# Values in one piece, and the low quarter of each maximum one step later

## What was changed

Four things. In the attention a step's product with V is one piece of 512 columns in every step (before, a piece of 128 and one of 384 with a product between them in three steps of four). A maximum step's low quarter (`L2`) is computed at the start of the next step, beside that step's first quarter (`H1`); the gain product (`D1`) and the second quarter (`H2`) stand before V, and ScalarE takes the gain between the two exponentials of the next step. Each of the four products has a bank of its own kind instead of a rotation (low quarters of the first 16 steps in a bank apart). In the expert slots, VectorE does one instruction for clip and multiply, then the low quarter of the slot before, the copy of y, rotary work, and the first and second quarters; TensorE transposes the next slot's rows ahead of gate/up.

```diff
-            def first_step(n):
-                v, k = n // STEPS, n % STEPS
...
-                pe.wait_ge(mx_taken, taken(v, 3 * k))
...
+            def product(n, item):
+                v, k = n // STEPS, n % STEPS
+                half = (slice(STACK, P), slice(0, STACK), slice(STACK, P), slice(0, STACK))[item]
+                keys = (slice(0, QUART), slice(QUART, HALF), slice(QUART, HALF), slice(0, QUART))[item]
+                j, rows = k // QT, slice(k % QT * P, (k % QT + 1) * P)
+                mm(product_bank(n, item).rearrange("p (c n) -> p c n", c=2), qs[v % 4][half, j, rows], ka[v // 2 % 2][half, :, keys],
+                   start=True, stop=True).then_inc(mx_scored, 1)
+            def first_step(n):                       # TensorE, in an expert slot, after gate_up(t)
+                if n % STEPS == 0:
+                    pe.wait_ge(q_loaded[n // STEPS], 64)
+                if n:
+                    pe.wait_ge(mx_taken, taken(n - 1, L2))
+                for item in (H1, D1, H2, L2):
+                    product(n, item)
...
             for t in range(SLOTS):                   # VectorE
-                if t >= 2:
-                    take_y(t - 2, (t - 2) % 4, t % 2, 16 * ((t - 2) // 4) if t >= 6 else None)
                 expert(t, t % 2)
+                for n in shared_with(t - 1):
+                    first_low(n)
+                if t >= 1:
+                    take_y(t - 1, (t - 1) % 4, (t - 1) % 2, 16 * ((t - 1) // 4) if t >= 5 else None)
...
                 for n in shared_with(t):
                     first_max(n)
...
             def expert(t, i):                        # VectorE
                 dve.wait_ge(silu_ready, t + 1)
-                nc.vector.tensor_scalar(act_g[i], act_g[i], CLAMP, -CLAMP, ALU.min, ALU.max).then_inc(clip_done, 1)
-                dve.wait_ge(clip_done, t + 1)
                 if t >= 2:
                     dve.wait_ge(y_ready, t - 1)
-                nc.vector.tensor_tensor(act_h[i], gu_ps[i][:, F:2 * F], act_g[i], ALU.mult).then_inc(act_ready, 1)
+                nc.vector.scalar_tensor_tensor(act_h[i], act_g[i], CLAMP, gu_ps[i][:, F:2 * F],
+                                               ALU.min, ALU.mult).then_inc(act_ready, 1)
...
             def group(g, p, last):                   # TensorE, one attention step
...
+                        if 2 * STEPS < n <= MAXIMA:
+                            pe.wait_ge(gain_ready, n)
+                            product(n - 1, L2)
                         if not last:
-                            score_first(u + 2, ahead, 1 - p, kt)
+                            pe.wait_ge(mx_taken, taken(n - 1, H1))
+                            product(n, H1)
...
-                        if kt % QT < QT - 1 and not last:
-                            scores(2 * p + h, h, p, kt + 1, s + 1, 0)
-                            values_between(2 * p + h, h, p, kt, s, u, (u + 2, ahead, 1 - p, kt))
-                            continue
                         for j in range(2):
-                                scores(2 * p + h, h, p, kt + 1, s + 1, j, free)
+                                scores(2 * p + h, h, p, kt + 1, s + 1, j)
...
                         if not last:
-                            score_second(u + 2, ahead, 1 - p, kt, True)
+                            pe.wait_ge(mx_taken, taken(n - 1, L2))
+                            product(n, D1)
+                            product(n, H2)
...
                         values(p, kt, s, u)
```

More of the change, by code:

```diff
@@ L219, in build @@
         mx_ps = [half_bank(4), half_bank(5), half_bank(6)]
-        first_mx_ps = mx_ps + [half_bank(1)]
         o_ps = half_bank(7)
-        wo_ps = mx_ps
+        wo_ps = mx_ps[1:] + mx_ps[:1]
         def side(o, s):
@@ L248, in build @@
         cos_done = sem("cos_done")
+        vector_cos_done = sem("vector_cos_done")
         sin_done = sem("sin_done")
@@ L271, in build @@
         silu_ready = sem("silu_ready")
-        clip_done = sem("clip_done")
         act_ready = sem("act_ready")
@@ L312, in build @@
         AHEAD = 2
-        PART_SLOTS = (1, 3, 5, 7, 9, 11, 14, 17, 20, 23, 26, 29)
+        PART_SLOTS = (1, 3, 5, 7, 9, 11, 13, 15, 19, 24, 29, 34)
         KEYS_LOAD, FIRST_LOAD, SECOND_LOAD = 11, 12, 16
@@ L349, in out_tiles, with product_bank, scored, taken @@
             return (range(0, KT), range(KT, KT + QT), range(KT + QT, NT))[n]
[L351 to L361, removed]
+        H1, D1, H2, L2 = range(4)
+        MAXIMA = 2 * G * STEPS
+        def product_bank(n, item):
+            if item == L2 and n < 2 * STEPS:
+                return half_bank(1)
+            return mx_ps[(2, 0, 1, 0)[item]]
+        def scored(n, item):
+            return 4 * n + item + 1
+        def taken(n, item):
+            return 3 * n + {H1: 1, H2: 2, L2: 3}[item]
         def key_block(kt):
@@ L582, in _ @@
                 gather_rows(t)
-                if part_at(t - 4) is not None and part_at(t - 4) + AHEAD < NP:
-                    q = part_at(t - 4) + AHEAD
+                if part_at(t - 5) is not None and part_at(t - 5) + AHEAD < NP:
+                    q = part_at(t - 5) + AHEAD
                     if q >= 3:
@@ L704, in high_part, with take_gain @@
                 act.activation(rope_hi[n][:, :], rope_a[n][:, :], ACT.Copy).then_inc(hi_ready, 1)
-            def take_gain(v, k):
-                act.wait_ge(mx_scored, scored(v, 4 * k))
-                act.activation(gain[k % 2], max_bank(v, 4 * k), ACT.Relu).then_inc(gain_ready, 1)
+            def take_gain(n):
+                act.wait_ge(mx_scored, scored(n, D1))
+                act.activation(gain[n % 2], product_bank(n, D1), ACT.Relu).then_inc(gain_ready, 1)
             def first_gains(steps):
                 for n in steps:
-                    take_gain(n // STEPS, n % STEPS)
+                    take_gain(n)
             def expert(t, i, last=False, beside=()):
-                act.wait_ge(gu_ready, t + 1)
-                act.activation(act_g[i], gu_ps[i][:, 0:F], ACT.Silu).then_inc(silu_ready, 1)
                 if not last:
@@ L722, in expert @@
                                    ACT.Copy).then_inc(rows_t_ready, 1)
+                act.wait_ge(gu_ready, t + 1)
+                act.activation(act_g[i], gu_ps[i][:, 0:F], ACT.Silu).then_inc(silu_ready, 1)
                 if t + 2 < SLOTS:
@@ L744, in _ @@
             store_y(SLOTS - 3, (SLOTS - 3) % 4)
[L746 to L760, removed]
+            for s in range(KT * 2 * G):
+                kt = s % KT
+                if s >= 2:
+                    act.wait_ge(products_done, s - 1)
+                for j in range(2):
+                    act.wait_ge(st_ready, 2 * s + j + 1)
+                    act.activation(probs[kt % 2][:, 2 * j:2 * j + 2, :].rearrange("p r q -> p (r q)"),
+                                   st_ps[j][:, :], ACT.Exp, scale=1.0 / math.sqrt(HD)).then_inc(exp_done, 1)
+                    n = 2 * STEPS + s - 1
+                    if j == 0 and 2 * STEPS <= n < MAXIMA:
+                        take_gain(n)
         @block.vector
@@ L890, in rope_sum @@
                     n, rows_q = (q - 1) % NB, part_rows(q - 1)
-                    dve.wait_ge(cos_done, q)
+                    by_vector = sum(vector_cos(o) for o in range(q))
+                    if vector_cos(q - 1):
+                        dve.wait_ge(vector_cos_done, by_vector)
+                    else:
+                        dve.wait_ge(cos_done, q - by_vector)
                     dve.wait_ge(sin_done, q)
@@ L903, in rope_sum, with rope_low_part @@
                                                 rope_a[n][0:rows_q, P:P + QUART], ALU.subtract).then_inc(rope_done, 1)
-            def rope_step(q):
+            def rope_low_part(q):
                 if 2 <= q <= NP + 1:
@@ L913, in rope_step, with rope_swap @@
                                             rope_hi[n][:, :].bitcast(F32), ALU.subtract).then_inc(lo_ready, 1)
+            def rope_swap(q):
                 if q < NP:
@@ L925, in rope_step @@
                         nc.vector.tensor_tensor(rope_a[n][0:rows_q, 0:HALF], projected(k, m)[0:rows_q, :],
-                                                cos_s[0:rows_q, k % 2 * HALF:(k % 2 + 1) * HALF], ALU.mult).then_inc(cos_done, 1)
+                                                cos_s[0:rows_q, k % 2 * HALF:(k % 2 + 1) * HALF], ALU.mult).then_inc(vector_cos_done, 1)
             dve.wait_ge(inverse_ready, 1)
@@ L934, in _ @@
             nc.vector.tensor_scalar(slot_ei[:, :], slot_e[:, :], float(E - 1), None, ALU.min).then_inc(experts_known, 1)
-            rope_step(0)
+            rope_swap(0)
             dve.wait_ge(gate_exp, 1)
@@ L939, in _, with take_first, take_high, take_low @@
             nc.vector.tensor_tensor(gate[:, 1, :], gate_t[:, 1, :], gate[:, 0, :], ALU.mult).then_inc(gates_ready, 1)
[L944 to L955, removed]
+            def take_first(n):
+                h, k = n // STEPS % 2, n % STEPS
```

(161 more changed lines are left out.)

## What the kernel has to compute

```python
xn = layernorm(x)                                        # x: (2, 1024, 256)
scores  = einsum('bhqd,bhkd->bhqk', Qr, Kr) / HEAD_DIM ** 0.5
weights = softmax(scores, axis=-1)                       # needs a maximum per query
out     = einsum('bhqk,bhkd->bhqd', weights, V_rep) @ W_o
for e in range(8):
    g = clip(silu(xn @ Wg[e]), -7.0, 7.0)
    moe = moe + ((g * (xn @ Wu[e])) @ Wd[e]) * w_e       # w_e is 0 where e is not chosen
return x + out + moe
```

## The kernel as it stood

| what | us |
|---|---|
| median of three runs | 531.8 |
| the profiled execution: its own time, its span | 535.31, 533.5 |
| TensorE, VectorE, ScalarE busy over the span | 509.2, 385.5, 408.0 |
| 110 to 160 (experts alone): TensorE busy of 50.00 | 45.71 |
| 160 to 213 (experts with maximum steps): TensorE, VectorE, ScalarE busy of 53.00 | 51.55, 37.26, 35.61 |
| 300 to 400 (attention): TensorE, VectorE, ScalarE busy of 100.00 | 99.13, 82.43, 95.57 |
| 230 to 470 (attention): maximum steps begun | 94 in 240 us |
| 230 to 470: mean of one exponential, of one gain on ScalarE | 1.024, 0.598 |

### One profiled run, no edit

How to read it: one execution, slowest core, us unless ns; L and a number is a source line. 1 busy time by engine, 2 the same in 40 slices (tenths; PEclk the granted TensorE clock), 3 DMA queues, 4 the chain that set the end, 5 groups by cost and what they waited for, 6 DMA issues and landing times.

```text
span 533.5 us, 11114 instructions
## 1 busy us (share of the span) xinstructions
PE 509.2 (95%) x4016; PEld 283.4 (53%) x4016; DVE 385.5 (72%) x907; ACT 408.0 (76%) x551; POOL 170.2 (32%) x214
## 2 busy tenths in 40 slices
PE   7999888889899989999999999999999999999997
PEld 7835777778788864444444444444434444344433
DVE  4684877679687657878878878888878878874123
ACT  2636655446456559999999999999999999998672
POOL 4005754445322100314264225424264134500000
PEclk9999999899899999999999999999999999999999
DMA  8981443664555312212222302303313302100101
GB/s 288 372 257 41 132 159 116 184 179 152 148 145 153 61 61 73 70 41 81 81 61 71 92 30 85 97 25 86 85 40 91 90 22 83 40 3 22 49 31 60
DMA packets 41429, 52.77 MB, mean 99 GB/s; under 512 B 9792, under 2 KB 27584, under 8 KB 41376
## 3 DMA queue, kind: packets, MB, share of 16 engines
q1 hardware_dynamic: 29152, 34.36, 21.6%
q0 software_dynamic: 3408, 9.31, 6.6%
q10 hardware_dynamic: 8816, 8.40, 4.8%
HBM read 36.18 MB, written 15.60 MB: 97 GB/s over the span
## 4 chain that ended last, share of the span: by engine, by line
PE 80%; DVE 12%; issue 4%; ACT 2%; DMA 1%; DVEq 0%; ACTq 0%
PE bank L1291 24%; PE bank L1281 11%; PE bank L1223 9%; PE bank L1165 8%; PE bank L1182 8%; PE bank L1233 5%; PE bank L1134 3%; PE bank L1328 3%; PE bank L1277 3%; DVE xn_t L955 2%; DVE xn L996 1%; PE bank L1124 1%; DVE xn L1029 1%; DVE rope_low L912 1%; PE bank L1201 1%
## 5 line engine op out<-in xcount | busy, mean ns | idle before, releaser
L753 ACT ACTIVATE big<-bank 128x1024 f32<-128x1024 f32 x256 | 249.8, 1024 | 12.3 <-PE bank L1281 11.1
L1291 PE MATMUL bank<-big,v_st 128*32 128x128 f32 (+2 forms) x1696 | 154.3, 435 | 2.1 <-DVE xn L1029 2.1
L1281 PE MATMUL bank<-qs,kb 64*128 64x512 f32 x512 | 131.2, 419 | 0.7 <-ACT big L753 0.7
L947 DVE TENSOR_REDUCE mx<-bank 128x1 f32<-128x512 f32 x128 | 87.7, 685 | 38.9 <-PE bank L1167 38.9
L952 DVE TENSOR_REDUCE mx<-bank 128x1 f32<-128x512 f32 x128 | 87.2, 681 | 13.8 <-PE bank L1182 11.9
L955 DVE CUSTOM_DVE_ANT_0 xn_t<-bank,xn_t 128x512 f32<-128x512 f32 x128 | 87.8, 686 | 1.2 <-ACT xn_t L709 0.2
L709 ACT ACTIVATE xn_t<-bank 128x512 f32<-128x512 f32 x128 | 76.2, 596 | 11.0 <-PE bank L1167 3.9
L1223 PEld LDWEIGHTS bank<-xn,work 128*128 128x128 f32 x624 | 77.3, 197 | 4.3 <-ACT work L686 1.0
L1223 PE MATMUL bank<-xn,work 128*128 128x128 f32 x624 | 78.3, 280 | 0.8 <-ACT xn L728 0.8
L1281 PEld LDWEIGHTS bank<-qs,kb 64*128 64x128 f32 x512 | 62.6, 184 | 29.5 <-ACT big L753 22.5
L1291 PEld LDWEIGHTS bank<-big,v_st 128*32 128x32 f32 x1696 | 33.7, 107 | 56.4 <-issue 53.8
(11 more groups left out here) (146 smaller groups left out, 586.5 us busy)
## 6 DMA issues: line engine op xcount, KB each, us to landing
qs<-q_hl SPq DMA_DIRECT2D x64, 128.0 KB, 2.8
rows_out<-xn ACTq DMA_DIRECT2D x37, 128.0 KB
ka<-k_hl SPq DMA_DIRECT2D x64, 64.0 KB
kb<-k_hl SPq DMA_DIRECT2D x64, 64.0 KB, 2.2
xs<-in_L_attn_x SPq DMA_DIRECT2D x4, 512.0 KB, 6.7
big<-in_L_ffn_Wg SPq DMA_DIRECT2D x16, 128.0 KB, 6.4
big<-in_L_ffn_Wu SPq DMA_DIRECT2D x16, 128.0 KB, 6.4
big<-in_L_ffn_Wd SPq DMA_DIRECT2D x16, 128.0 KB, 6.4
```

The costliest lines, as they stand in the source:

```text
L753: act.activation(probs[kt % 2][:, 2 * j:2 * j + 2, :].rearrange("p r q -> p (r q)"), st_ps[j][:, :], ACT.Exp, scale=1.0 / math.sqrt(HD)).t ...
L947: nc.vector.reduce_max(mx[h][:, STEPS + k, 0:1], max_bank(v, i), axis=X_AXIS).then_inc(mx_taken, 1)
L1281: last = mm(out[i], kb[p][half[i], kt // QT, keys], qs[q][half[i], j, :], start=False, stop=True, skip_group_check=kt % QT > 0)
L1291: last = mm(o_ps[32 * r:32 * (r + 1), columns], v_st[p][:, key_block(kt), :], probs[kt % 2][:, r, columns], start=(kt == 0 and columns.sta ...
```

## A guess before measuring

TensorE was taken to set the pace in expert slots with maximum products; in the attention ScalarE was busy 95.57 of 100 us. Sum: 531.8 + 18.7 - 8 - 3 = 539.5 us, range 528 to 549 in 8 of 10 cases.

## Timing with the edit

Run time went up by 5.4%.

The kernel after takes 562.03 us (median of 10 runs, 558.83 to 564.13) against 533.19 us for the kernel before on the same chip: ratio 1.0543, 95% interval 1.0513 to 1.0573. It is slower by more than the forecast. The profiled execution took 562.24 us, its span is 560.4 us.

The account below looks back on a forecast made before the run.

Parts of the forecast that it names:

- -8 us: Attention: the step of 2.55 us can fall to about 2.48 us, 112 x 0.07 = -8 us.
- about as long as ScalarE's round: Attention: the new order's loop, low quarter to its maximum to next gain product to values, sized only against ScalarE's round.
- ScalarE's unbroken round: Attention, strongest way to the other side: step falls to 2.35 us, -22 us, total 529 us; faster by over 0.3%: 0.18.
- The saving by one piece: Attention: values in one piece take 1.00 us against 1.15 us in two; only part of TensorE's gain can be kept.
- the eleven waits in the expert slots: Expert slots: products wait for the previous step's low quarter in eleven of sixteen steps, 11 x 1.7 = +18.7 us.
- the gain of the faster slots: Expert slots: shorter VectorE work and earlier transposes fill most of TensorE's 4.3 us idle from 110 to 160 us: -3 us.

## Looking back

### Why the prediction was right in direction and wrong in size

- **The main cause** of the slowdown lies in the attention: the low quarter's maximum on VectorE came into a closed loop with TensorE. The gain product of a step uses the bank that holds the low quarter of the step before, so it waits for that maximum; values (the product with V) stand behind it in TensorE's order, and the next low quarter behind values. One turn is 0.47 + 0.68 + 0.02 + 0.04 + 0.50 + 1.00 = 2.71 us, against 2.55 us for a step before, and the attention grew from 327.4 to 347.8 us, 20.4 of the 28.8 us between the medians. With that maximum cut from 0.69 to 0.29 us the attention took 325.9 us (the kernel 539.44 us); with the same work cut from another quarter's maximum, off the loop, it took 347.9 us (563.8 us).
- **The wrong step** is the term "-8 us" for the attention, from "the step of 2.55 us can fall to about 2.48". It measured +20.4 us. The prediction had named the loop, but only as "about as long as ScalarE's round", without adding it up. The trace of the kernel before would have given it. There a pair of products behind values took 0.43 us:

```profile
301.61 0.43 PE bank L1182
...
302.83 0.43 PE bank L1165
```

With 0.685 us for the maximum, 0.43 us for the next pair and 1.00 us for values that is 2.55 us before any hand-over, longer than the prediction's 2.35 us for ScalarE's unbroken round and already a whole step of the kernel before. Instead, a saving of TensorE's time was booked, which pays only if TensorE's own work is what ends last.
- **The saving by one piece** was also no saving in itself. In the kernel before, with one piece in every step and nothing else changed, the time rose from 533.45 to 539.23 us: the short first piece had been filling the time in which TensorE waits for the gain. And with the low quarter's maximum shortened, the step came down to 2.55 us and not below, since ScalarE's round (2.44 us) and TensorE's (2.45 us) take turns, with hand-overs 5.02 us for two steps.
- **Right: the eleven waits in the expert slots.** Forecast were 11 waits of 1.7 us, 18.7 us; the trace shows 11 waits, 17.6 us, with Silu, multiply and maximum between gate/up and the products as read from the trace before.
- **Mis-sized: what these waits cost.** The forecast for the stage before the attention was 18.7 - 3 = 15.7 us more; the two profiles show 6.5 us, and the medians leave 8.4 us. The waits were booked as pure loss, but TensorE had already waited 12.8 us there, for the multiply and for the copy of y, and those waits went away. With the low quarter put back into its own slot alone, the kernel took 548.44 us, 13.6 us less, and TensorE still waited 6.6 us for that maximum, 11.0 us less: the late low quarter was worth about 11 to 14 us.
- **Not refuted: the gain of the faster slots,** "-3 us". With the low quarter back in its own slot, and the other changes of the slots kept, the first exponential started at 191.1 us, against 196.2 and 192.6 us in two profiles of the kernel before's code for this stage: 1.5 to 5.1 us earlier. These two differ so much that a few us of this stage can't be read more finely; TensorE's granted clock in the first was 0.68 from 95 to 100 us and 0.83 from 140 to 150 us, and in the second 1.00 from 60 to 190 us.
- **The range** ended at 549 us. The direction was no luck: it came from the experts' waits, which were real. But the larger part of the loss came from a term that had been booked with the opposite sign. That the run with the shortened maximum lands on the forecast's 539.5 us is chance: its attention is 1.5 us shorter than before and not 8, and the stage ahead 5.6 us longer (201.8 against 196.2 us) and not 15.7.

### What to carry to other kernels

When a change moves an operation across engines' orders, write down each closed loop that it makes (product, reduction, bank free, next product) and add up the durations and hand-overs; a step can't be shorter than one turn of the longest loop, however much idle time each engine has. A split that looks like overhead may be filling a wait: look at what the engine does beside the split before joining it. And an operation that is put off to the next round must not stand behind that round's own dependent work in its engine's queue when another engine waits for it.

### What was not expected of the hardware

A pair of products in the two 64-row halves is not one price. Behind other pairs of this kind a pair took 0.23 us in the chain; behind values, which run in 32-column tiles, it took 0.43 to 0.48 us. The Trainium skill, "TensorEngine Tiling (Array Packing)", section "Key Properties", says that a change of the tiling mode drains TensorE; the 0.43 us right behind values agree with it. They do not show the drain apart, since pairs that had waited for another engine, and started idle, took 0.50 us too.

After three of the eleven new waits TensorE's granted clock fell in the expert slots, between its levels of 2.4 and 1.2 GHz. For the wait that ended at 163.82 us, the windows of the kernel after (busy us and count of each engine, then the granted clock as a share of 2.4 GHz, DMA share, GB/s) show it from 163 to 170 us, and full speed again from 170 us:

```profile
163.00:166.50 3.50, 2.68 (x9) 1.85 (x10) 0.76 (x3) 1.07 (x2) 0.00 (x0) 0.71 0.99 268
166.50:170.00 3.50, 2.75 (x19) 2.56 (x17) 1.91 (x4) 1.06 (x3) 0.94 (x1) 0.80 0.54 126
170.00:175.00 5.00, 4.21 (x29) 3.64 (x30) 2.35 (x6) 2.11 (x4) 0.94 (x1) 1.00 0.13 39
```

VectorE was busy from 160.35 us on with rotary work, two maxima, the multiply and, last, the low quarter's maximum; TensorE, whose gate/up ended earlier, was idle for the last 1.85 us before 163.82 us. Then a down product, two transposes and a gate/up took 4.72 us, and one slot later, at full speed, 3.07 us:

```profile
164.55 2.01 PE bank L1228 x4
166.56 0.43 PE bank L1210 x2
166.98 2.28 PE bank L1218 x16
...
171.52 1.06 PE bank L1228 x4
172.59 0.22 PE bank L1210 x2
172.81 1.79 PE bank L1218 x16
```

So some 1.6 us beyond the wait itself followed it. The same came after the waits that ended at 142.85 us (1.87 us long) and at 149.92 us (1.63 us), with a granted clock of 0.50, the lower level, from 145 to 147 and from 151 to 153 us: from the four products to the end of the next gate/up TensorE took 5.4 us each time, where it took 3.8 us from 130.58 us on. The prediction had counted no such cost. Not all of it need be new: in its own profile the kernel before has such stretches too, 0.68 from 95 to 100 us and 0.83 from 140 to 150 us. With the low quarter back in its own slot, where 6.6 us of these waits were left, the granted clock was 1.00 from 110 to 191 us. That the waits are the cause is argued from the order of events; no run here shows it apart.
